# FFN token shift in half pieces behind the key branch's squares, and the second LayerNorm one step later

### What is the reference?

```python
def attn(x, w_in, b_in, w_out, b_out):          # x is already layer-normed
    x_proj = (x @ w_in.T + b_in).reshape(b, l, 16, -1)
    q, k, v = jnp.split(x_proj, 3, axis=-1)
    att = jnp.einsum('blhd,bmhd->blmh', q, k) * scale
    att = jax.nn.softmax(att, axis=2)
    opt = jnp.einsum('blmh,blhd->blhd', att, v).reshape(b, l, d)
    return opt @ w_out.T + b_out

def ffn(x, W_r, W_k, W_v, mu_r, mu_k):          # x is already layer-normed
    x_prev = jnp.concatenate([jnp.zeros((B, 1, C), x.dtype), x[:, :-1, :]], axis=1)
    xr = mu_r * x + (1.0 - mu_r) * x_prev
    xk = mu_k * x + (1.0 - mu_k) * x_prev
    r = jax.nn.sigmoid(jnp.einsum('btc,dc->btd', xr, W_r))
    k = jnp.einsum('btc,dc->btd', xk, W_k)
    return r * jnp.einsum('btc,dc->btd', jnp.square(jax.nn.relu(k)), W_v)

x = x + attn(layernorm(x), w_in, b_in, w_out, b_out)
x = x + ffn(layernorm(x), W_r, W_k, W_v, mu_r, mu_k)
```

### Which lines change?

The list of steps is changed, and the arithmetic is not. After each O group the LayerNorm statistics and the normalisation stand one step later (13 and 15 + 2 lt in place of 12 and 14 + 2 lt). The key side of the token shift moves by up to one step with them (`turn` 19 in place of 18 for the windows that have no turn of their own, 16 + 2 lt in place of 15 + 2 lt). The receptance side, four pieces of two halves at steps 27, 29, 31 and 33, becomes eight pieces of one half at steps 31 to 38, each right behind the square of one F group. The last window keeps its own order.

```diff
--- before.py
+++ after.py
@@ -162,17 +162,16 @@
     for lt in range(4):
         for half in range(2):
             put(10 + 2 * lt + half, "grp", "O", w, half, lt)
-        put(12 + 2 * lt, "ln2", w, lt)
-        put(14 + 2 * lt, "norm", "ln2", w, lt)
-    turn = {0: 20, 1: 20, 3: 24}.get(w, 18)
+        put(13 + 2 * lt, "ln2", w, lt)
+        put(15 + 2 * lt, "norm", "ln2", w, lt)
+    turn = {0: 20, 1: 20, 3: 24}.get(w, 19)
     for lt in range(4):
-        put(max(turn, 15 + 2 * lt), "mixk", w, lt)
+        put(max(turn, 16 + 2 * lt), "mixk", w, lt)
     if w == 6:
         late = -1
-    for lt in range(4):
-        put(27 + late + 2 * lt, "mixr", w, lt)
     for c in range(8):
         put(30 + late + c, "grp", "F", w, c, 0)
+        put(31 + late + c, "mixr", w, c // 2, c % 2)
     for half in range(2):
         for lt in range(4):
             put(38 + late + 8 * half + lt, "grp", "R", w, half, lt)
@@ -992,8 +991,9 @@
                     e.wait_ge(s_m, 16 * w + (2 if w < 7 else 4) * lt + hf + 1)
                     e.tensor_tensor(tile3(xkT, hf, lt), tmix(hf), h2(hf, lt, -1), op=OP.add).then_inc(s_xk, 1)
             elif kind == "mixr" and (item[1] < 7 or item[2] < 2):
-                _, w, lt = item
-                for hf in range(2):
+                w, lt = item[1], item[2]
+                halves = item[3:] if w < 7 else (0, 1)
+                for hf in halves:
                     k = 8 * w + 2 * lt + hf
                     if w == 7:
                         e.wait_ge(s_xk, k + 1)
@@ -1002,10 +1002,10 @@
                     else:
                         e.wait_ge(s_xk, 8 * w + 7 + hf)
                     e.tensor_tensor(tmix(hf), tile3(xrT, hf, lt), mu3(24, hf), op=OP.mult).then_inc(s_m, 1)
-                for hf in range(2):
+                for hf in halves:
                     e.wait_ge(s_m, 16 * w + (8 + 2 * lt if w < 7 else 2 + 4 * lt) + hf + 1)
                     e.tensor_tensor(tile3(xrT, hf, lt), tmix(hf), h2(hf, lt, -1), op=OP.add).then_inc(s_xr, 1)
-                if lt == 3:
+                if lt == 3 and halves[-1] == 1:
                     e.wait_ge(s_xr, 8 * (w + 1))
                     first = bass.AP(h2T, 15, [[8 * 528, 128], [528, 8]])
                     if w % 4 == 3:
```

### What did one profiled run look like?

How to read it: one execution, slowest core, us unless ns; L and a number is a source line. 1 busy time by engine, 2 the same in 40 slices (tenths; PEclk the granted TensorE clock), 3 DMA queues, 4 the chain that set the end, 5 groups by cost and what they waited for, 6 DMA issues and landing times.

```text
span 1559.5 us, 25960 instructions; the slowest of 8 cores (1550.6 to 1559.5 us)
## 1 busy us (share of the span) xinstructions
PE 1319.6 (85%) x6396; PEld 452.0 (29%) x6396; DVE 1385.6 (89%) x2338; ACT 1327.9 (85%) x1515; POOL 753.3 (48%) x840
## 2 busy tenths in 40 slices
PE   3676769889898899779998799888997899889858
PEld 2221223223232233223332233222332233223224
DVE  5699989899999899998988799998999899898974
ACT  4788989889899899889989799888998899888842
POOL 3211102596137751496134942496326941497582
PEclk9887889999999999999999999999999999999979
DMA  8998366686844354512763145512653135233632
GB/s 239 194 164 168 81 142 148 134 141 145 248 119 136 82 175 143 136 34 79 238 144 82 54 142 174 111 62 88 211 134 82 55 132 179 82 98 106 209 116 81
DMA packets 156116, 206.23 MB, mean 132 GB/s; under 512 B 123139, under 2 KB 123139, under 8 KB 143110
## 3 DMA queue, kind: packets, MB, share of 16 engines
q1 hardware_dynamic: 154438, 185.71, 40.3%
q0 software_dynamic: 1536, 18.88, 9.3%
HBM read 170.99 MB, written 37.76 MB: 134 GB/s over the span
## 4 chain that ended last, share of the span: by engine, by line
issue 33%; PE 26%; DVE 18%; POOL 13%; ACT 5%; DMA 4%; DVEq 1%; SPq 0%; POOLq 0%; ACTq 0%
PE pacc L662 19%; DVE srow L686 6%; DVE srow L682 6%; PE sg L593 5%; POOL x_r L1038 3%; ACT srow L805 2%; DVE st L704 2%; POOL xrT L981 2%; DMA wbuf<-wscr 2%; POOL xkT L993 2%; DVE st L705 2%; PE pacc L653 1%; POOL tmp L1004 1%; POOL optT L1045 1%; POOL rs_t L946 1%
## 5 line engine op out<-in xcount | busy, mean ns | idle before, releaser
L805 ACT ACTIVATE srow<-srow,nm 128x2048 f32<-128x2048 f32 x404 | 808.5, 2004 | 63.2 <-DVE srow L686 62.4
L686 DVE TENSOR_SCALAR_CACHE_REDUCE srow<-sg,nm 128x1024 f32<-128x1024 f32 x404 | 506.8, 1280 | 28.9 <-PE sg L593 25.8
L682 DVE TENSOR_SCALAR_CACHE_REDUCE srow<-sg 128x1024 f32<-128x1024 f32 x404 | 483.8, 1221 | 19.1 <-PE sg L593 13.5
L593 PE MATMUL sg<-kb,qb 64*128 64x512 bf16 x2048 | 320.2, 390 | 133.5 <-DVE srow L686 71.2
L805 ACT ACTIVATE x_ln<-x_ln,nm 128x2048 f32<-128x2048 f32 x108 | 216.9, 2008 | 43.8 <-DVE x_ln L686 43.8
L662 PE MATMUL pacc<-wbuf,optT 128*128 128x512 bf16 x928 | 220.9, 381 | 1.7
L662 PE MATMUL pacc<-hT,wbuf 128*128 128x512 bf16 x768 | 199.5, 406 | 8.4 <-DMA wbuf<-wscr 2.7
L1031 POOL TENSOR_TENSOR opb<-tmp,alpha 128x512 bf16<-128x512 f32 x56 | 58.2, 1044 | 277.1 <-DVE alpha L770 210.4
L662 PE MATMUL pacc<-xkT,wbuf 128*128 128x512 bf16 x544 | 139.0, 402 | 36.6 <-ACT tmp L878 26.8
L593 PEld LDWEIGHTS sg<-kb,qb 64*128 64x128 bf16 x2048 | 63.4, 94 | 365.2 <-issue 365.2
L682 DVE TENSOR_SCALAR_CACHE_REDUCE x_ln<-sg 128x1024 f32<-128x1024 f32 x108 | 132.0, 1222 | 30.4 <-PE sg L593 29.3
(11 more groups left out here) (94 smaller groups left out, 1479.6 us busy)
## 6 DMA issues: line engine op xcount, KB each, us to landing
wbuf<-wscr SPq DMA_DIRECT2D x91, 1024.0 KB, 5.7
x_r<-x_in SPq DMA_DIRECT2D x50, 512.0 KB, 7.9
out_tm<-x_r SPq DMA_DIRECT2D x64, 256.0 KB, 2.7
wscr<-wpk POOLq DMA_DIRECT2D x14, 1024.0 KB, 12.8
hscr<-kb SPq DMA_DIRECT2D x24, 256.0 KB, 8.0
x_ln<-x_in SPq DMA_DIRECT2D x8, 512.0 KB, 11.9
srow<-x_in SPq DMA_DIRECT2D x6, 512.0 KB, 18.3
srow<-wscr SPq DMA_DIRECT2D x3, 1024.0 KB, 5.3
```

What stands on the lines that cost most here:

```text
L593: mm = e.matmul(sg[(2 * n + ab) % 3][:, h * 512:(h + 1) * 512], qb[r0:r0 + 64, qo:qo + 128], kb[r0:r0 + 64, ko + h * 512:ko + (h + 1) * 51 ...
L682: e.tensor_scalar(s_rows(r, 0), src, 1.0, BIG, op0=OP.mult, op1=OP.min, accum_out=col).then_inc(s_row, 1)
L686: e.tensor_scalar(s_rows(r, 1), src, 1.0, nm[:, (r % 4) * 2:(r % 4) * 2 + 1], op0=OP.mult, op1=OP.min, accum_out=col).then_inc(s_row, 1)
L805: e.activation(s_full(r), s_full(r), AF.Exp, bias=nm[:, (r % 4) * 2 + 1:(r % 4) * 2 + 2], scale=-1.0, accum_out=zb[:, zc:zc + 1]).then_inc ...
```

### How long did it take before?

| | before |
|---|---|
| measured time, median of 3 | 1563.74 us (1560.8 to 1564.34) |
| span of the profiled execution, slowest core | 1559.5 us (cores: 1550.6 to 1559.5) |
| PE busy (tensor matmul) | 1319.6 us (85%) |
| DVE busy (VectorE) | 1385.6 us (89%) |
| ACT busy (ScalarE) | 1327.9 us (85%) |
| POOL busy (GpSimd) | 753.3 us (48%) |
| mean granted clock, slowest core | 0.955 |

### Faster or slower?

Slower: a run takes 1.6% more time than it did.

The changed kernel takes 1586.0 us (1584.58 to 1588.64), beside 1562.27 us for the kernel before in the same runs: ratio 1.0156, 95% interval 1.014 to 1.0172. It is slower by about 24 us.

The account below looks back on a forecast made before the run. The prediction took VectorE as the limit in most steps, ScalarE close behind, and GpSimd in the F stage. It summed 32 - 25 + 18 - 11 = 14 us, about half on the path, 7 us: 1557 us, between 1545 and 1569.

Parts of the forecast that it names:

- slow outcome: Whole kernel: ends slower, at about 1571 us, if both stalls fall on a ScalarE without slack; chance of slower 0.24.
- the stall before R's first tanh: Start of R: the tanh waits 3 to 4 us for the receptance input, about 25 us lost over seven windows.
- the longer wait for the key pieces: TensorE's first F group: waits up to 2.75 us more in each of four windows, 11 us lost.
- the old ReLU waits: F stage: ScalarE's ReLU waits behind whole receptance pieces on GpSimd, 32.1 us before; most of the 32 us go.
- The LayerNorm a step later: After each O group: removes most of VectorE's 18.4 us of waits for GpSimd's additions, 18 us gained.
- Half of the sum on the path: Whole kernel: of the 14 us that the terms sum to, about half, 7 us, shortens the time.

### Why was the prediction wrong?

I forecast 1557 us, 0.4% faster, with slower at 0.24. Measured was 1586.0 us, 1.6% slower, outside the range. The prediction's slow outcome, 1571 us, had two conditions: that the stall before R's first tanh and the longer wait for the key pieces fall wholly on the path, and that the old ReLU waits had been hidden. The first held, with more than the sizes given; the second did not. So the slow side was foreseen for one reason that held and one that did not.

**The main cause.** The changed kernel is slower because R's first tanh waits for the last half of the receptance input, 45.8 us in seven windows, 6.5 us each. Dated by VectorE's score tiles, the steps around it (38 to 44) took 60 us longer on core 0, and 55 to 60 us on the eight cores. With the receptance pieces alone changed to halves and the LayerNorm left where it was, the kernel had the same wait (46.0 us) and the same ratio (1.0152 against 1.0156). With the halves three steps sooner, and nothing else different from the changed kernel, the wait was gone and the time was 1546.9 us, 1.1% faster than before. So it is neither the cutting nor the interleaving that costs, but that no half may start before the first square, which leaves GpSimd idle for 4.8 us in the window read, before and within 26 us of work with a deadline. With a buffer of its own for the halves' scratch, at the steps of the changed kernel, the kernel took 1564.7 us: about 25 of the 60 us came from the tanh sharing its buffer with all eight halves, the other 35 us from the late input itself.

**The step that failed: the size of the stall at the tanh, 25 us forecast, 60 us measured.** The prediction had GpSimd's side right: an input ready 30 to 33 us after the key pieces (31.3 measured). It had the deadline wrong. It took about 2.75 us a step and put the tanh near 28 us after the key pieces; in this stage a step takes 2.37 us once the ReLU waits are gone, and ScalarE was ready after 25.1 us. In the kernel before, the same tanh started 28.8 us after the key pieces, with ReLU waits on the way. The change itself made the deadline come sooner. Hence a wait of 6.5 and not 3 to 4 us. Then the wait was booked at its own length, and it costs more: TensorE idles 6.8 us behind it, its next group takes 3.3 us in place of 1.9, and VectorE stands 8.3 us.

**The ReLU waits: 32 us forecast, 35 us measured.** This term was right. The 35 us hold a little more than waits: behind one of them in a window, TensorE's next group had taken 3.23 us in place of 1.90. So little or nothing of these waits had been hidden.

**The LayerNorm a step later: 18 us gained and 11 us lost at F's first group; measured 22 us gained and 26 us lost there.** The prediction charged the loss to four windows whose key pieces start a step later, but it came in six; in the seventh TensorE had waited 4.7 us before and waited 4.5 us after. The reason is that GpSimd's chain of key pieces takes 25 us without a break and ends at almost the same time as before (in those six windows of core 0 it began 58.7 to 59.4 us after the window's first step before, and 58.4 to 59.0 us after). Whatever VectorE and TensorE gain ahead of it they wait for at F's first group. The rest is the slower groups behind waits of 2.9 to 4.0 us, where before there was no wait or one of 1.5 us at most. Alone, this part of the change made the kernel 0.6% faster, since an F stage that starts later has shorter ReLU waits (11 us less); with the halves, which remove those waits anyway, it added nothing that can be measured (1.0152 without it, 1.0156 with it).

**Half of the sum on the path.** The prediction took 14 us and halved it, as if the row buffers hid a part of each term. They did not: dated by VectorE's steps every term came through whole or larger, those lost and those won.

What stays open: how the 60 us divide between the wait and the slower groups behind it was read from the trace alone, and no run held TensorE busy through the wait.

### What carries over to other kernels?

When work on an in-order engine is spread out to let short urgent pieces through, check the other end: add up what stands between its first piece and the one that somebody waits for, set it against the deadline at the pace of that stage after the change, and do not let the engine idle before it. Start the spread as early as its inputs allow. A gain ahead of an engine that sets the end of a stage is given back at the next wait for it.

### What did the runs show of the hardware?

TensorE's long waits cost more than their length. The stretches around the one at the tanh, on core 4 of the changed kernel (us, then busy time of each engine, granted clock as a share, DMA):

```profile
1250.00:1256.00 6.00, 5.95 (x32) 2.01 (x33) 6.00 (x11) 6.00 (x8) 5.71 (x7) 1.00 0.43 142
1256.00:1265.00 9.00, 2.22 (x12) 0.70 (x11) 4.31 (x8) 2.38 (x4) 7.28 (x8) 0.76 0.06 25
1265.00:1270.00 5.00, 5.00 (x20) 1.60 (x18) 1.43 (x3) 4.36 (x7) 0.00 (x0) 0.75 0.00 0
1270.00:1276.00 6.00, 6.00 (x32) 2.05 (x32) 6.00 (x11) 6.00 (x7) 0.86 (x1) 1.00 0.49 175
```

The clock was fully granted (2.4 GHz) in the busy stretches ahead of the wait and later behind it. It was 0.76 on the mean in the stretch with the 6.8 us in which TensorE ran nothing, and still 0.75 in the 5 us behind it, in which TensorE was busy throughout: the lower level of 1.2 GHz for part of both. The next group of eight matmuls took 3.32 us against 1.90. The seven such groups behind the tanh's wait took 3.3 to 3.6 us; a group behind a wait of 1.3 us in the kernel before took 1.89. The changed kernel has two such places a window, at F's first group and at R's third, where the kernel before has one, in this window behind a ReLU wait of 2.8 us (3.23 us). The Trainium skill, page "TensorE: Matmul & The Clock Gate", section "What's actually happening", says that an idle array is gated to 1.2 GHz and that activity releases it; the traces agree. The Trainium skill, page "Perfetto Trace Analysis", section "Optimization Strategy", advises to find the gaps of the engine of interest within one regime of the kernel and what ended them; here the busy shares of the whole span hardly moved (VectorE 89% to 87%), while the wait of 45.8 us in seven pieces named the cause.
